# A graph convolution that aggregates before its product, row by row, a type table for the first layer, and one exponential less in five

## The edit

It has three parts. (1) The first layer's K goes from 7 blocks to 6: the 128 columns of the type embedding are multiplied by their weight rows once, into a table of three types (high parts in rows 0 to 2, low parts in rows 32 to 34), and a one-hot product of 35 rows adds it; the eight weights of that stage are split by ScalarE and VectorE where GpSimd did it. (2) The graph convolution scales the normalized rows by dinv, sums them over the summed adjacency with features on partitions, and multiplies the sums by W, tile by tile; each tile's statistics, both normalizations in one formula, its turn and its value product follow behind it. The node array acc itself is normalized after the value products. (3) In the attention loop the fifth score block of five has one exponential, in f32; VectorE rounds it to f16.

```diff
-LAYERS = ((7, 896, "1"), (7, 768, "2"), (6, 768, "3"))
-WMAX = 7 * 448
+LAYERS = ((6, 896, "1"), (7, 768, "2"), (6, 768, "3"))
...
-                v = w.rearrange("(k p) n -> p k n", p=128)[:, :, c * Oc:(c + 1) * Oc]
+                v = w[0:128 * K, :].rearrange("(k p) n -> p k n", p=128)[:, :, c * Oc:(c + 1) * Oc]
...
                     raw, hi, lo = wraw[:, 0:k * n], whi[:, g % 2, 0:k * n], wlo[:, g % 2, 0:k * n]
+                    if g == v_pieces[0]:
+                        hi, lo = v0_hi[:, :], v0_lo[:, :]
                     pool.wait_ge(sem("w_in"), 16 * (g + 1))
-                    if g >= 2 and g not in (first_part, first_part + 1):
+                    if g >= 2 and g not in (first_part, first_part + 1, v_pieces[0]):
                         pool.wait_ge(sem(pieces[g - 2][3]), pieces[g - 2][4])
...
-            split_to(gcn_pieces[1])
-            power("n2", rstd)
+            for h in range(2):
+                half = rstd[:TP, 5 * h:5 * h + 5]
+                pool.wait_ge(sem("variance"), 1 + powers("n2") + h)
+                pool.tensor_tensor(half, half, minus_half[:TP, 0:5], ALU.pow).then_inc(sem("rstd_ready"), 1)
+            split_to(v_pieces[0])
+            for m in range(NT):
+                pool.wait_ge(sem("variance"), 1 + powers("n2") + 2 + m)
+                pool.tensor_tensor(two_rstd[:TP, m, :], two_rstd[:TP, m, :], minus_half[:TP, 0:2], ALU.pow
+                                   ).then_inc(sem("rstd_ready"), 1)
             split_to(v_pieces[1])
...
+                    if product and when == "early" and n + 1 < FIRST_LATE:
+                        weights_high(n + 1)
...
                         if stored:
+                            if n + 1 == FIRST_LATE:
+                                for q in range(2):
+                                    act.wait_ge(sem(f"early_out{q}"), 2 * EARLY_STORES)
...
+            def weights_high(g):
+                raw, hi, _ = first_weights(g)
+                act.wait_ge(sem("w_in"), 16 * (g + 1))
+                if g >= 2:
+                    act.wait_ge(sem("y_full"), NT * (g - 1))
+                act.activation(hi, raw, ACT.Copy).then_inc(sem("w_high"), 1)
...
+            for m in range(NT):
+                act.wait_ge(sem("staged"), staged_before("n2") + m + 1)
+                act.activation(rows_hi[:TP, m, :], gcn_stage[:TP, m % 2, :], ACT.Copy).then_inc(sem("y_high"), 1)
...
+            for k in range(KD):
+                act.wait_ge(sem("z_full"), 18 * NT + k + 1)
+                for q, (c0, w) in enumerate(NODE_COLS):
+                    ins = act.activation(hT_hi[:, k, c0:c0 + w], ps[:, 3 * (k % 2) + q, 0:w], ACT.Copy)
+                ins.then_inc(sem("sums_high"), 1)
+            act.wait_ge(sem("gcn_biased"), 1)
...
+            for m in range(NT):
+                if m == 6:
+                    act.wait_ge(sem("gcn_added"), 2 * 5)
+                    spread(act, node_view(x3_dram[0:5 * TP, :]), lambda lo, hi: acc[lo:hi, 0:5, 0:D], "x3_out")
+                transposed_tile("n4", KD, ACT.Copy, m, 2)
+            act.wait_ge(sem("gcn_added"), 2 * NT)
+            spread(act, node_view(x3_dram[5 * TP:, :]), lambda lo, hi: acc[lo:hi, 5:NT, 0:D], "x3_out")
...
-                            act.activation(p_hi[:TP, h2, 2 * kp:2 * kp + 2, 0:QC], p.rearrange("p (a b) -> p a b", b=QC),
-                                           ACT.Exp, scale=HD ** -0.5).then_inc(sem("p_high"), 1)
+                            if kp < 4:
+                                act.activation(p_hi[:TP, h2, 2 * kp:2 * kp + 2, 0:QC], p.rearrange("p (a b) -> p a b", b=QC),
+                                               ACT.Exp, scale=HD ** -0.5).then_inc(sem("p_high"), 1)
...
+            def types_low(n):
+                dve.wait_ge(sem("type_high"), n + 1)
+                low = type_part(n)[32:TYPE_ROWS]
+                dve.tensor_tensor(low, ps[32:TYPE_ROWS, type_bank(n), 0:448], low, ALU.subtract
+                                  ).then_inc(sem("types_ready"), 1)
+            def weights_low(g, i):
+                raw, hi, lo = (t[:, 448 * i:448 * (i + 1)] for t in first_weights(g))
+                if i == 0:
+                    dve.wait_ge(sem("w_high"), g + 1)
+                ins = dve.tensor_tensor(lo, raw, hi, ALU.subtract)
...
+                    ins.then_inc(sem("w_split"), 1)
+            normalize_stats("n0", lambda: [types_low(n) for n in range(2)] + [weights_low(0, i) for i in range(3)])
...
+                            if 2 <= m < 2 + KD and n + 1 < FIRST_LATE:
+                                weights_low(n + 1, m - 2)
+                            if n == 1 and m >= 4:
+                                types_low(m - 2)
...
+            def half_rows(h):
+                tiles = range(5 * h, 5 * h + 5)
+                dve.wait_ge(sem(f"m0_back{h}"), PARTS)
+                av = acc[:TP, 5 * h:5 * h + 5, 0:D]
+                signal(dve.tensor_tensor(av, av, first_back[:TP, 5 * h:5 * h + 5, :], ALU.add), "m0_added", h + 1)
+                for m in tiles:
+                    for q in range(2):
+                        ins = dve.bn_stats(stats[:TP, m, q, :], acc[:TP, m, 384 * q:384 * (q + 1)])
+                then(ins)
+                for m in tiles:
+                    ins = dve.bn_aggr(meanvar[:TP, m, :], stats[:TP, m, :, :])
+                then(ins)
+                r = slice(5 * h, 5 * h + 5)
+                dve.tensor_scalar(rstd[:TP, r], meanvar[:TP, r, 1:2].rearrange("p m o -> p (m o)"), 1e-5, None, ALU.add
+                                  ).then_inc(sem("variance"), 1)
+                dve.wait_ge(sem("rstd_ready"), 1 + powers("n2") + h)
+                then(dve.tensor_tensor(scaled[:TP, r], rstd[:TP, r], dinv[:TP, r], ALU.mult))
+                for m in range(5 * h, 5 * h + 6):
+                    if m in tiles:
+                        if m >= 2:
+                            dve.wait_ge(sem("y_high"), 18 * NT + m - 1)
+                            dve.wait_ge(sem("y_free"), 2 + 24 * NT + m - 1)
+                        dve.tensor_scalar(gcn_stage[:TP, m % 2, :], acc[:TP, m, 0:D], meanvar[:TP, m, 0:1], scaled[:TP, m:m + 1],
+                                          ALU.subtract, ALU.mult).then_inc(sem("staged"), 1)
+                    if m > 5 * h:
+                        i = m - 1
+                        dve.wait_ge(sem("staged"), staged_before("n2") + i + 1)
+                        dve.wait_ge(sem("y_high"), 18 * NT + i + 1)
+                        dve.tensor_tensor(rows_lo[:TP, i, :], gcn_stage[:TP, i % 2, :], rows_hi[:TP, i, :], ALU.subtract
+                                          ).then_inc(sem("y_free"), 1)
+            for h in range(2):
+                half_rows(h)
             dve.wait_ge(sem("bias_in"), PARTS * 4)
             for m in range(NT):
...
+            for k in range(KD):
+                dve.wait_ge(sem("sums_high"), k + 1)
+                for q, (c0, w) in enumerate(NODE_COLS):
+                    ins = dve.tensor_tensor(hT_lo[:, k, c0:c0 + w], ps[:, 3 * (k % 2) + q, 0:w], hT_hi[:, k, c0:c0 + w],
+                                            ALU.subtract)
+                ins.then_inc(sem("z_free"), 1)
...
+            def gcn_row(m):
+                dve.wait_ge(sem("y_full"), 24 * NT + m + 1)
+                for c in range(2):
+                    av = acc[:TP, m, 384 * c:384 * (c + 1)]
+                    dve.scalar_tensor_tensor(av, ps[:TP, gcn_bank(m) + c, 0:384], dinv[:TP, m:m + 1], av, ALU.mult, ALU.add
+                                             ).then_inc(sem("gcn_added"), 1)
+                for c in range(2):
+                    dve.wait_ge(sem("gcn_added"), 2 * m + c + 1)
+                    ins = dve.bn_stats(stats[:TP, m, c, :], acc[:TP, m, 384 * c:384 * (c + 1)])
+                then(ins)
+                then(dve.bn_aggr(meanvar[:TP, m, :], stats[:TP, m, :, :]))
+                dve.tensor_scalar(two_rstd[:TP, m, 0:1], meanvar[:TP, m, 1:2], 1e-5, None, ALU.add)
+                dve.tensor_scalar(two_rstd[:TP, m, 1:2], meanvar[:TP, m, 1:2], 1.0 + 1e-5, 1e-10, ALU.mult, ALU.add
+                                  ).then_inc(sem("variance"), 1)
+            def twice_normalized(m):
+                s = n1_stage[:TP, m % 2, :]
+                if m >= 2:
+                    dve.wait_ge(sem("t_full"), turned_before("n4") + 2 * (m - 1))
+                dve.wait_ge(sem("rstd_ready"), 1 + powers("n2") + 2 + m)
+                then(dve.scalar_tensor_tensor(s, acc[:TP, m, 0:D], meanvar[:TP, m, 0:1], n1_w[:TP, :], ALU.subtract, ALU.mult))
+                dve.scalar_tensor_tensor(s, s, two_rstd[:TP, m, 1:2], n1_b[:TP, :], ALU.mult, ALU.add
+                                         ).then_inc(sem("staged"), 1)
+            dve.wait_ge(sem("affine_in"), PARTS * 2)
+            for m in range(NT + 2):
+                if m < NT:
+                    gcn_row(m)
+                if m == NT - 1:
+                    dve.nop().then_inc(sem("v_low"), 2)
```

(143 more changed lines are left out.)

218 lines of the change are left out of this document (106 added, 112 removed).

## The program it belongs to

```python
# N = 1250 nodes, D = 768; layernorm without weights
h = concat([layernorm(x), node_emb[node_type]], axis=-1)      # 768 + 128 columns
for three layers:                                              # relational graph convolution
    xw = einsum('nd,rde->rne', h, w_rel)                       # 3 relations
    h = relu(mean of xw[edge_type, src] at dst + h @ w_root + bias)
x = x + h
x = x + top1_experts(layernorm(x))                             # 8 experts, 768 -> 384 -> 768
# graph convolution over 40,000 edges and one loop for each node
h = layernorm(x) @ W
msg = h[src] * deg_inv_sqrt[src] * deg_inv_sqrt[dst]
x = x + (segment_sum(msg, dst) + b)
# transformer block, on z
z = layernorm(x)
xn = layernorm(z) * norm1_w + norm1_b
q, k, v = xn @ qkv_w.T + qkv_b                                 # 12 heads of 64
attn = softmax(q @ k.T * scale)
z = z + (attn @ v) @ proj_w.T + proj_b
x = x + z + top2_experts(layernorm(z) * norm2_w + norm2_b)
```

## Baseline

| | |
|---|---|
| time, median of 3 runs | 3727.25 us (3726.73 to 3730.1) |
| profiled execution | 3726.93 us, span 3724.9 us |
| granted TensorE clock, mean | 0.89 |
| TensorE busy | 3067.3 us (82%) |
| VectorE busy | 1881.6 us (51%) |
| ScalarE busy | 816.9 us (22%) |
| GpSimd busy | 487.4 us (13%) |

### Its profile

The page is one execution under the profiler, slowest core; times in us unless marked ns, Lnnn a source line. Parts: engine busy times, 40 slices in busy tenths (PEclk is TensorE's granted clock), DMA queues, the critical chain, the costliest instruction groups (busy, mean ns, idle before and its releaser), DMA issues. The chain is left out here.

```text
span 3724.9 us, 65266 instructions
## 1 busy us (share of the span) xinstructions
PE 3067.3 (82%) x22308; PEld 2319.9 (62%) x22309; DVE 1881.6 (51%) x4289; ACT 816.9 (22%) x1614; POOL 487.4 (13%) x252
## 2 busy tenths in 40 slices
PE   4999998889999999999994582948788878765786
PEld 3655654447778888888883462836555765553564
DVE  7677766761121111211118454164777677777342
ACT  1000001110010000100001241101644654452353
POOL 2010010000001110110106322100000000002222
PEclk7999999989999999999996695968888988885898
DMA  4011122011200000000011463020000000003675
GB/s 107 18 45 56 42 78 64 1 25 48 53 15 15 30 28 13 18 31 19 26 31 36 140 212 89 13 62 17 5 14 13 3 11 13 14 13 93 181 187 126
DMA packets 78473, 186.64 MB, mean 50 GB/s; under 512 B 8400, under 2 KB 49598, under 8 KB 75256
## 3 DMA queue, kind: packets, MB, share of 16 engines
q1 hardware_dynamic: 54902, 98.69, 8.3%
q10 hardware_dynamic: 13530, 50.47, 5.0%
q0 software_dynamic: 9888, 35.49, 4.1%
HBM read 138.33 MB, written 50.10 MB: 51 GB/s over the span
## 5 line engine op out<-in xcount | busy, mean ns | idle before, releaser
L1460 PE MATMUL ps<-whi,hT_hi 128*125 128x384 f16 (+1 forms) x1840 | 620.6, 337 | 24.1 <-DVEq L1246 13.2
L1461 PE MATMUL ps<-wlo,hT_hi 128*125 128x384 f16 (+1 forms) x1840 | 619.6, 337 | 0.0
L1462 PE MATMUL ps<-whi,hT_lo 128*125 128x384 f16 (+1 forms) x1840 | 619.1, 336 | 0.0
L1559 PE MATMUL ps<-y_hi,adj 125*125 125x384 f16 (+1 forms) x1500 | 495.8, 332 | 0.0
L1560 PE MATMUL ps<-y_lo,adj 125*125 125x384 f16 (+1 forms) x1500 | 495.8, 332 | 0.0
L438 POOL CAST whi<-wraw 128x2304 f16<-128x2304 f32 (+4 forms) x40 | 84.4, 2110 | 2211.3 <-PE ps L1462 2115.6
L1038 DVE SCALAR_TENSOR_TENSOR acc<-ps,inv_cnt,acc 125x384 f32 (+1 forms) x180 | 115.1, 640 | 498.7 <-PE ps L1560 498.7
L1460 PEld LDWEIGHTS ps<-whi,hT_hi 128*125 (+1 forms) x1840 | 253.8, 138 | 93.4 <-issue 22.5
L1461 PEld LDWEIGHTS ps<-wlo,hT_hi 128*125 (+1 forms) x1840 | 254.1, 138 | 64.2 <-issue 0.5
L1462 PEld LDWEIGHTS ps<-whi,hT_lo 128*125 (+1 forms) x1840 | 253.6, 138 | 64.2
L773 ACT ACTIVATE p_hi<-ps 125x500 f16<-125x500 f32 x300 | 269.7, 1072 | 7.1 <-PE ps L1780 7.1
(11 more groups left out here) (279 smaller groups left out, 6379.9 us busy)
## 6 DMA issues: line engine op xcount, KB each, us to landing
wraw<-in_rel SPq DMA_DIRECT2D x6, 1568.0 KB, 6.8
wraw<-in_wi SPq DMA_DIRECT2D x8, 1152.0 KB, 5.6
w_raw<-in_wo SPq DMA_DIRECT2D x8, 1152.0 KB
wraw<-in_w SPq DMA_DIRECT2D x8, 1152.0 KB, 5.7
w_raw<-in_w SPq DMA_DIRECT2D x8, 1152.0 KB
wraw<-in_rel SPq DMA_DIRECT2D x6, 1344.0 KB, 6.3
wraw<-in_rel SPq DMA_DIRECT2D x6, 1152.0 KB, 5.6
token_rows<-packed_rows SPq DMA_DIRECT2D x20, 336.0 KB
```

Of the source, the lines that this page charges most:

```text
L1460: pe.matmul(p, xh, wh, start=first, stop=False)
L1461: pe.matmul(p, xh, wl, start=False, stop=False)
L1462: return pe.matmul(p, xl, wh, start=False, stop=last)
L1559: pe.matmul(ps[:TP, 2 + u, 0:Oc], x, ys_hi[:TP, s, 0:Oc], start=(s == 0), stop=False)
```

## A guess before measuring

The prediction took TensorE in the graph convolution to be short of work, not speed, and ScalarE to have no idle time in the softmax loop. Its terms, -75 - 20 - 8 - 12 = -115 us, gave 3612 us, range 3570 to 3665.

## Measured

The kernel now needs 3.8% less time.

The changed kernel takes 3587.62 us (median of three runs, 3580.93 to 3589.39), against 3727.25 us before: a ratio of 0.9619, with a 95% interval of 0.9597 to 0.9641. It is 140 us faster. The profiled execution has a span of 3585.8 us at a mean granted clock of 0.904 (3724.9 us and 0.890 before).

What follows compares the result with a forecast made beforehand.

Steps and rivals of the forecast that it cites:

- the graph convolution's idle TensorE: Graph convolution: TensorE lacks work; earlier sums and a row pipeline close most of the second hole, counted as -75 us.
- the early products: Early stage: 160 of 1,680 matmuls fall away, 30 us; counted as 20 us since VectorE takes over weight splits.
- the start: Kernel start, before the first product: dropping the type embedding shortens it by about 8 us.
- the attention loop: Softmax loop: one exponential of ten fewer on ScalarE, 0.2 us counted in each of sixty iterations, 12 us.
- 18 us for sums that begin before all rows are staged: Graph convolution: source sums can start after the first half's rows, some 18 us earlier.
- The sum 18 + 42 + 20 us: Graph convolution saving, about -80 us, taken as -75 us because another acc normalization moves behind the values.
- its 42 us: Graph convolution: the sums still left when the last row is staged, 42 us, entered in the saving's sum.
- the 76 us at 0.81: Value products before the change: 76 us for 59 us of work at clock 0.81; predicted to run at full clock.
- 160 products fewer at 0.19 us: Early products: 160 matmuls of 448 columns saved at full clock, 30 us before the allowance for VectorE's weight splits.
- The rival that the copy would lie open: Softmax loop: added copy exposed, 1.2 us sixty times; with a serial row pipeline about 3760 us; slower given 0.04.

## Review

### Why the prediction was right, and which terms were mis-sized

The kernel became 140 us faster (3727.25 to 3587.62 us); the prediction was 115 us faster, 3612 us, with a range that held the result. Its two largest causes came in the order forecast, the graph convolution's idle TensorE first and the early products next; the start, forecast as the smallest, gave more than the attention loop.

**The main cause: the hole between the graph convolution and the value products closed.** Before, TensorE stood still for 38.5 us while VectorE made statistics over all rows twice (9.3 us each), normalized them (6.0 us) and waited 5.9 us for a store; then it turned the rows in 39.5 us at a granted clock of 0.50. After, each row's statistics, normalization and turn follow its product, and TensorE is busy 71.2 of 77.8 us at a clock of 0.97. The stage went from 351.3 to 282.4 us, 68.9 us less; the prediction had 75 us. With the row pipeline alone taken apart (all products, then all normalizations and turns) the stage took 23.2 us longer, so the pipeline itself carries a third of it: it hides the turns. Of the hole's 38.5 us only 4.7 us came back in that run. What closed it is thus what the run kept: statistics that follow each row, one formula for both normalizations, and the normalization of the node array moved behind the value products. These were not run one without the other, so how the rest divides among them is open.

**Wrong within that term: what stands ahead of the hole.** The prediction counted 18 us for sums that begin before all rows are staged, that is, normalized and split for TensorE. They did begin 15 us earlier relative to the experts' end, but they took 98.8 us where their columns need 63 us (an estimate: 360 products of 417 columns on average, by the 0.189 us that 448 columns take at full clock). A gain that no term of the prediction names stood against this: the new order needs no turn ahead of its products, and the old one spent 29.8 us on it and on the wait behind it. With the second turns taken apart, products and sums ended 196.4 us after the experts, against 208.9 us before, so about 12 us are left of both gains. The sum 18 + 42 + 20 us is therefore right in size partly by luck: the turn that it left out paid for most of what the sums lost, and its 42 us is, where the prediction gives it, the length of the sums that remain, which is work and no saving. Nor did the value products gain from the clock: the 76 us at 0.81 that were read for them begin inside the second turn; by themselves they took 64.4 us at 0.96 before and 67.3 us at 0.93 after.

Two waits of 13 us each show where the sums lost. In the first, VectorE adds and measures the second half of the rows and stages nothing, and then GpSimd splits a weight of the convolution beside the staging: two operations that took 0.17 and 1.27 us in the first half take 2.04 and 5.57 us, half of the wait.

```profile
2241.54 4.54 POOL L490 TENSOR_TENSOR wlo<-wraw,whi 128x2304 f16<-128x2304 f32 x1
...
2241.51 5.57 DVE L1355 TENSOR_SCALAR gcn_stage<-acc,meanvar,scaled 125x768 f32<-125x768 f32 x2
```

In the second, the bias addition of ten rows stands on VectorE ahead of the moves that free TensorE's banks. With that addition moved behind the first moves, the second gap fell from 12.99 to 2.06 us and the stage by 13.4 us. No run took the weight splits of this stage off GpSimd.

**Mis-sized: the early products, 20 us predicted, 42.8 us measured.** The prediction counted 160 products fewer at 0.19 us, 30 us, less 10 us since VectorE takes over the splitting of the weights. Both parts were wrong. Taking the splits off GpSimd was no net cost but the larger gain: with GpSimd splitting again, and the smaller type table kept, the early stage took 25.8 us longer. GpSimd's two passes over a weight piece (8.9 us) held back VectorE's permutation operands (for the products that sort the edges), so that an operation of 0.30 us took 6.18 us; TensorE then idled 3.4 us at a round border and came back at a granted clock of 0.50. Work of about the same size on GpSimd whose results nobody uses cost 26.8 us in the changed kernel, so it is the collision and not the dependence on the weights. And the columns were over-counted: a tile's step fell only by 0.13 us, from 6.07 to 5.94 us (medians), 80 x 0.13 = 10 us, since the one-hot product of 35 rows takes 0.61 us from the start of the product before it to the start of the one after it, where two full products stand 0.38 us apart. With the same table spread over 128 rows the stage fell by another 17.3 us, and the kernel to 3562.43 us. Of the 42.8 us, 25.8 us are thus the collision and 17.0 us the rest. The traces place most of what the columns leave of that rest: a weight piece without the embedding's block takes GpSimd 7.7 us in place of 8.9 us, and TensorE's waits at the borders are then 2.3 us in place of 3.4 us, so that it is idle 24.1 us in the stage with GpSimd splitting the smaller pieces and 30.8 us before. No run shows this apart.

**Under-sized: the start, 8 us predicted, 16.4 us measured.** The embedding that left was expected to give its own time. Before, its 30 operations took 16.0 us, and two of them took 6.27 and 2.88 us in place of 0.35 us beside GpSimd's weight split: some 8 us of collision, about what the forecast lacks. With GpSimd splitting the first weights again, and no embedding, the collision falls on other operations (one of 0.17 us takes 5.28 us), and 7.3 us of the 16.4 us come back.

**Right: the attention loop, 12 us predicted, 12.7 us measured.** One exponential fewer in ten frees 0.47 us of ScalarE in each of 60 rounds, 28 us, and about half of it was kept: the six loops fell from 319.1 to 304.4 us, and with the exponential put back on ScalarE and VectorE's copy (0.42 us) taken out they took 319.9 us. A round's step was 4.67 to 4.89 us before; after, it is 4.20 and 4.33 us in the first two rounds of a loop and 4.5 to 4.7 us in the later ones. What holds the later ones, the copy or another wait, was not run apart. The rival that the copy would lie open, 1.2 us in each round, did not come: VectorE had 2.3 of 12 us free, and the loops became shorter with the copy in them. After the change VectorE is busy up to 11.07 of 12 us and ScalarE 11.77, so little is left for this lever.

### What to carry to other kernels

When a stage's TensorE idles between two blocks of row-wise work, look first for passes over all rows that can follow each row; the gain is the hole and the half clock behind it, not the columns. Before moving work between GpSimd and VectorE, look in the trace for VectorE operations that are many times longer than their like while GpSimd runs: moving that work off GpSimd can pay, even if VectorE must then do it (25.8 us here). Count a product with few rows (35 here) by the starts of its neighbours, not by its columns.

### What the runs showed of the hardware that was not expected

- Which VectorE operations GpSimd holds up depends on the operation and on where it reads. In these traces an addition of two SBUF operands (0.95 us) took up to 5.29 us beside a GpSimd pass, and a one-input operation on f16 in SBUF 6.18 instead of 0.30 us; one that reads PSUM took 0.62 us in both cases, and statistics over rows 0.54 us in both. The section "Who interferes with whom" of the Trainium skill's "SBUF — State Buffer" says that an operation with two SBUF inputs, or one in a mode of two ports, contends with GpSimd, and that others do not; the measurements agree for the two inputs and for PSUM, and no run here shows the mode.
- It goes both ways. In the changed kernel the ten bias additions took 15.01 us beside a GpSimd cast of 2.39 us; in the run with GpSimd's early splits the same additions took 8.77 us and that cast 6.66 us. The same section says that the order of issue decides who blocks. No run here shows that order: the additions began 3.99 us ahead of the cast in the one case and 4.07 us ahead of it in the other.
- A product on 35 rows between products on 128 costs 0.23 us more than its columns (0.61 against 0.38 us over its two borders), and nothing more when it is padded to 128 rows. The Trainium skill, "TensorEngine Tiling (Array Packing)", section "Key Properties", says that a change of tiling mode drains TensorE; the measured steps fit it, but no run here shows which mode was chosen.
